# Batch 0's input norm, transposes and K and V products in two halves of two tiles

## What was changed

Batch 0's input norm becomes two norms of two tiles each, with semaphore counts of their own. VectorE applies tiles 0 and 2, ScalarE tiles 1 and 3. Transposes, evacuations and K and V products of tiles 0 and 1 come before those of tiles 2 and 3. K and V weights are loaded from ScalarE's queue, mats and the second half of x move up in SyncE's queue, and V's high part is made by ScalarE instead of VectorE. One filler product less runs at the start. In VectorE's list the bias of tile 0 now stands before the second half's low part, and the bias of tile 1 behind it.

```diff
-        WARM_START, WARM_Y = 13, 3
+        WARM_START, WARM_Y = 12, 3
...
-            load_x(0)
-            sp.dma_start(w_att[:, :, D_MODEL:2 * D_MODEL], w_qkvo[:, :, D_MODEL:2 * D_MODEL]).then_inc(wk_in, 16)
+            load_x(0, range(1))
             sp.dma_start(mats[:, :], c_mats).then_inc(mats_in, 16)
-            sp.dma_start(w_att[:, :, 2 * D_MODEL:QKV], w_qkvo[:, :, 2 * D_MODEL:QKV]).then_inc(wv_in, 16)
+            load_x(0, range(1, 2))
...
-            inverse_root(0)
+            inverse_root(LN_IN[0], slice(0, 2))
             pool.wait_ge(wkH_ready, 1)
             nc.gpsimd.tensor_tensor(wL[:, :, D_MODEL:2 * D_MODEL], w_att[:, :, D_MODEL:2 * D_MODEL],
                                     wH[:, :, D_MODEL:2 * D_MODEL], ALU.subtract).then_inc(wkL_ready, 1)
+            inverse_root(LN_IN[1], slice(2, TILES))
             pool.wait_ge(wqH_ready, 1)
...
-            inverse_root(1)
+            inverse_root(LN_IN[2])
...
-            turn(y_sb, 0, BANK_TURNED_Y, halves(y_front, y_back, 0), yT_psum, wide=True)
+            turn(y_sb, 0, BANK_TURNED_Y, [(y_front, 1), (y_back, 1), (y_front, 2), (y_back, 2)], yT_psum, range(2), wide=True)
             warm(WARM_Y)
-            keys_values(0, range(TILES))
+            keys_values(0, range(2))
+            turn(y_sb, 0, BANK_TURNED_Y, [(y_front, 1), (y_back, 1), (y_front, 2), (y_back, 2)], yT_psum, range(2, TILES),
+                 wide=True)
+            keys_values(0, range(2, TILES))
             queries(0, range(1))
...
+            act.dma_start(w_att[:, :, D_MODEL:2 * D_MODEL], w_qkvo[:, :, D_MODEL:2 * D_MODEL]).then_inc(wk_in, 16)
+            act.dma_start(w_att[:, :, 2 * D_MODEL:QKV], w_qkvo[:, :, 2 * D_MODEL:QKV]).then_inc(wv_in, 16)
             act.wait_ge(setup_pool, 1)
             nc.scalar.activation(scratch[:, :], neg_half[:, :], ACT.Relu)
             act.wait_ge(wk_in, 16)
             nc.scalar.copy(wH[:, :, D_MODEL:2 * D_MODEL], w_att[:, :, D_MODEL:2 * D_MODEL]).then_inc(wkH_ready, 1)
-            ln_apply(0, y_sb[:, 0], rows(x_sb, 0), y_back)
-            out_turned(zH, 0, BANK_TURNED_Y, yT_psum, yH_ready, wide=True)
+            act.wait_ge(wv_in, 16)
+            nc.scalar.copy(wH[:, :, 2 * D_MODEL:QKV], w_att[:, :, 2 * D_MODEL:QKV]).then_inc(wvH_ready, 1)
+            ln_apply(LN_IN[0], y_sb[:, 0], rows(x_sb, 0), y_back, range(1, 2))
+            out_turned(zH, 0, BANK_TURNED_Y, yT_psum, yH_ready, wide=True, parts=range(1))
+            ln_apply(LN_IN[1], y_sb[:, 0], rows(x_sb, 0), y_back, range(3, TILES))
+            out_turned(zH, 0, BANK_TURNED_Y, yT_psum, yH_ready, wide=True, parts=range(1, 2))
             act.wait_ge(wq_in, 16)
...
-            ln_stats(0, rows(x_sb, 0), lambda t: dve.wait_ge(x_in[0][t // 2], 16))
-            ln_apply(0, y_sb[:, 0], rows(x_sb, 0), y_front)
-            dve.wait_ge(wv_in, 16)
+            for n, pair in ((LN_IN[0], FRONT), (LN_IN[1], BACK)):
+                take_stats(n, rows(x_sb, 0), pair, lambda t: dve.wait_ge(x_in[0][t // 2], 16))
+                variance(n, pair)
+            ln_apply(LN_IN[0], y_sb[:, 0], rows(x_sb, 0), y_front, FRONT, range(1))
+            dve.wait_ge(wvH_ready, 1)
             v_cols = slice(2 * D_MODEL, QKV)
-            v = own(nc.vector.tensor_copy(wH[:, :, v_cols], w_att[:, :, v_cols]))
-            dve.wait_ge(dve_local, v)
             nc.vector.tensor_tensor(wL[:, :, v_cols], w_att[:, :, v_cols], wH[:, :, v_cols],
                                     ALU.subtract).then_inc(wvL_ready, 1)
-            low_turned(0, BANK_TURNED_Y, yH_ready, yL_ready, wide=True)
+            low_turned(0, BANK_TURNED_Y, yH_ready, yL_ready, range(1), wide=True)
+            ln_apply(LN_IN[1], y_sb[:, 0], rows(x_sb, 0), y_front, BACK, range(2, 3))
+            dve.wait_ge(bias_in, 16)
+            keys_values(0, range(1))
+            low_turned(0, BANK_TURNED_Y, yH_ready, yL_ready, range(1, 2), wide=True)
+
             def x1_here(t):
                 dve.wait_ge(x_in[1][t // 2], 16)
 
-            take_stats(1, rows(x_sb, 1), FRONT, x1_here)
-            dve.wait_ge(bias_in, 16)
-            keys_values(0, range(1))
-            take_stats(1, rows(x_sb, 1), BACK, x1_here)
+            take_stats(LN_IN[2], rows(x_sb, 1), FRONT, x1_here)
             keys_values(0, range(1, 2))
-            variance(1)
-            ln_apply(1, y_sb[:, 1], rows(x_sb, 1), y_front)
+            take_stats(LN_IN[2], rows(x_sb, 1), BACK, x1_here)
+            variance(LN_IN[2])
+            ln_apply(LN_IN[2], y_sb[:, 1], rows(x_sb, 1), y_front)
             keys_values(0, range(2, TILES))
```

More of the change, by code:

```diff
@@ L33 @@
 GROUP = CHUNKS // W_GROUPS
-NORMS = 4 * BATCHES
-LN_ATT, LN_X1, LN_MOE = (2, 4), (3, 5), (6, 7)
+NORMS = 4 * BATCHES + 1
+LN_IN = (0, 1, 2)
+LN_ATT, LN_X1, LN_MOE = (3, 5), (4, 6), (7, 8)
 LN_EPS = 1e-5
@@ L197, in attention_moe_kernel @@
         wkL_ready = sem("wkL_ready")
+        wvH_ready = sem("wvH_ready")
         wvL_ready = sem("wvL_ready")
@@ L268, in _, with load_x @@
         def _(sp):
-            def load_x(b):
+            def load_x(b, halves=range(2)):
                 rows = x[b].rearrange("(t p) d -> p t d", p=P)
-                for n in range(2):
+                for n in halves:
                     tiles = slice(2 * n, 2 * n + 2)
                     sp.dma_start(x_sb[:, b, tiles], rows[:, tiles]).then_inc(x_in[b][n], 16)
-            load_x(0)
-            sp.dma_start(w_att[:, :, D_MODEL:2 * D_MODEL], w_qkvo[:, :, D_MODEL:2 * D_MODEL]).then_inc(wk_in, 16)
+            load_x(0, range(1))
             sp.dma_start(mats[:, :], c_mats).then_inc(mats_in, 16)
-            sp.dma_start(w_att[:, :, 2 * D_MODEL:QKV], w_qkvo[:, :, 2 * D_MODEL:QKV]).then_inc(wv_in, 16)
+            load_x(0, range(1, 2))
             sp.dma_start(bias_sb[:, :], bias_rows.partition_broadcast(P)).then_inc(bias_in, 16)
@@ L303, in _, with inverse_root @@
             pool.wait_ge(setup_pool, 1)
-            def inverse_root(n):
+            def inverse_root(n, tiles=slice(0, TILES)):
                 pool.wait_ge(ln_var, n + 1)
-                nc.gpsimd.tensor_tensor(rstd[:, n, :], vareps[:, n, :], neg_half[:, :], ALU.pow).then_inc(ln_rstd, 1)
+                nc.gpsimd.tensor_tensor(rstd[:, n, tiles], vareps[:, n, tiles], neg_half[:, tiles],
+                                        ALU.pow).then_inc(ln_rstd, 1)
             def low_gu(c, j, s):
@@ L384, in halves, with turn @@
                 return [(front, 2 * b + 1), (front, 2 * b + 2), (back, 2 * b + 1), (back, 2 * b + 2)]
-            def turn(src, b, first, ready, psum_sem, wide=False):
-                for t in range(TILES):
+            def turn(src, b, first, ready, psum_sem, tiles=range(TILES), wide=False):
+                for t in tiles:
                     pe.wait_ge(*ready[t])
@@ L399, in turn_rows @@
                 read = (1, 1, 3, 3) if WIDE[b] else (1, 1, 2, 3)
-                turn(y_sb, b, 4 * b, [(o_ready, TILES * b + n + 1) for n in read], oT_psum, WIDE[b])
+                turn(y_sb, b, 4 * b, [(o_ready, TILES * b + n + 1) for n in read], oT_psum, wide=WIDE[b])
             def queries(b, parts=range(KD)):
@@ L652, in _, with out_turned @@
         def _(act):
-            def out_turned(dst, b, first, psum_sem, ready, wide=False):
-                for n in range(2):
+            def out_turned(dst, b, first, psum_sem, ready, wide=False, parts=range(2)):
+                for n in parts:
                     act.wait_ge(psum_sem, KD * b + n + 1)
@@ L662, in center, with ln_apply @@
                     nc.scalar.activation(dst[:, t, :], src[t], ACT.Identity, bias=shift[:, n, t:t + 1]).then_inc(ready, 1)
-            def ln_apply(n, dst, src, ready):
+            def ln_apply(n, dst, src, ready, tiles=BACK):
                 act.wait_ge(shift_ready, n + 1)
-                for t in BACK:
+                for t in tiles:
                     nc.scalar.activation(dst[:, t, :], src[t], ACT.Identity, bias=shift[:, n, t:t + 1],
@@ L763, in _ @@
             keys(0, range(2))
-            ln_apply(1, y_sb[:, 1], rows(x_sb, 1), y_back)
+            ln_apply(LN_IN[2], y_sb[:, 1], rows(x_sb, 1), y_back)
             keys(0, range(2, TILES))
@@ L868, in take_stats, with variance @@
                     stats_at[n, t] = own(nc.vector.bn_stats(stats[:, n, t, :], tiles[t]))
-            def variance(n):
-                for t in range(TILES):
+            def variance(n, which=range(TILES)):
+                for t in which:
                     dve.wait_ge(dve_local, stats_at[n, t])
@@ L875, in variance @@
                 dve.wait_ge(dve_local, v)
-                nc.vector.tensor_scalar(vareps[:, n, :], mv[:, n, :, 1], LN_EPS, None, ALU.add).then_inc(ln_var, 1)
+                r = slice(which[0], which[-1] + 1)
+                nc.vector.tensor_scalar(vareps[:, n, r], mv[:, n, r, 1], LN_EPS, None, ALU.add).then_inc(ln_var, 1)
             def ln_stats(n, tiles, ready=None):
@@ L880, in ln_stats, with ln_apply @@
                 variance(n)
```

(7 more changed lines are left out.)

## The program it belongs to

```python
x = L0_attn_x                                   # 2 batches x 512 tokens x 256, float32
x = x + _layernorm(attention(_layernorm(x)))    # linear attention, 16 heads
x = x + _layernorm(moe(_layernorm(x)))          # 32 experts, the best 8 per token

# attention: y is the normed x
Q = relu(y @ Wq.T + bq) * decay
K = relu(y @ Wk.T + bk) * decay
V = y @ Wv.T + bv
KV, Ksum = K.T @ V, K.sum()                     # per head
out = (Q @ KV) / (Q . Ksum + 1e-6) @ Wo.T + bo
```

## The kernel as it stood

| what | value |
|---|---|
| time, median of 3 runs | 269.33 us |
| span of the profiled execution | 265.9 us |
| TensorE (PE) busy | 251.5 us, 95% |
| VectorE (DVE) busy | 175.9 us, 66% |
| ScalarE (ACT) busy | 135.2 us, 51% |
| GpSimd (POOL) busy | 123.5 us, 46% |
| TensorE busy in the first 6 us / from 6 to 10 us / from 10 to 16 us | 4.81 / 2.57 / 6.00 us |

### One profiled run, no edit

How to read it: one execution, slowest core, us unless ns; L and a number is a source line. 1 busy time by engine, 2 the same in 40 slices (tenths; PEclk the granted TensorE clock), 3 DMA queues, 4 the chain that set the end, 5 groups by cost and what they waited for, 6 DMA issues and landing times.

```text
span 265.9 us, 3788 instructions
## 1 busy us (share of the span) xinstructions
PE 251.5 (95%) x1156; PEld 201.6 (76%) x1156; DVE 175.9 (66%) x363; ACT 135.2 (51%) x265; POOL 123.5 (46%) x113
## 2 busy tenths in 40 slices
PE   8799989999999799999999999999999999999980
PEld 2687868777888687877887778888888888888760
DVE  3966877777699663876565547875455565565655
ACT  3463443765645654744547755554553545535421
POOL 2311331134655555237556353657555566555511
PEclk9999999999999999999999999999999999999997
DMA  6999910000000000000000000110000000000002
GB/s 201 305 423 427 420 78 2 0 0 1 2 0 1 0 0 2 0 0 0 0 0 0 4 0 0 43 41 0 0 0 0 0 0 0 0 0 0 0 0 79
DMA packets 5165, 13.50 MB, mean 51 GB/s; under 512 B 961, under 2 KB 4161, under 8 KB 4385
## 3 DMA queue, kind: packets, MB, share of 16 engines
q1 hardware_dynamic: 5152, 13.35, 13.1%
HBM read 12.30 MB, written 1.05 MB: 50 GB/s over the span
## 4 chain that ended last, share of the span: by engine, by line
PE 68%; DVE 16%; ACT 6%; issue 5%; POOL 1%; DMA 1%; DVEq 0%; POOLq 0%; ACTq 0%
PE psum L378 39%; PE psum L367 27%; DVE glu L1043 4%; DVE glu L1047 2%; DVE x_sb L900 2%; ACT glu L722 2%; PE psum L393 2%; DVE stats L868 2%; DVE rest L1030 1%; DMA x_sb<-in_x 1%; ACT split L695 1%; ACT guH L690 1%; POOL rstd L308 1%; DVE y_sb L888 1%; ACT split L728 1%
## 5 line engine op out<-in xcount | busy, mean ns | idle before, releaser
L312 POOL TENSOR_TENSOR guL<-w_raw,guH 128x512 fp32r<-128x512 f32 x48 | 62.5, 1303 | 94.6 <-ACT guH L690 94.6
L378 PE MATMUL psum<-zH,guH 128*128 128x512 f32 x192 | 75.8, 395 | 0.3 <-POOL guL L312 0.3
L367 PE MATMUL psum<-split 128*128 128x512 f32 x288 | 74.3, 395 | 0.5 <-ACT split L728 0.5
L378 PE MATMUL psum<-zH,guL 128*128 128x512 f32 x192 | 74.8, 389 | 0.0
L728 ACT CAST split<-glu 128x512 fp32r<-128x512 f32 x48 | 29.8, 621 | 68.4 <-DVE glu L1047 66.0
L367 PEld LDWEIGHTS psum<-split 128*128 128x128 f32 x288 | 53.9, 188 | 12.7 <-issue 0.9
L316 POOL TENSOR_TENSOR split<-w_raw,split 128x256 fp32r<-128x256 f32 x48 | 50.0, 1042 | 20.8 <-ACT split L695 20.8
L378 PE MATMUL psum<-zL,guH 128*128 128x512 f32 x192 | 59.2, 389 | 0.0
L1037 DVE TENSOR_TENSOR split<-glu,split 128x512 fp32r<-128x512 f32 x48 | 33.5, 699 | 29.9 <-ACT split L728 29.7
L378 PEld LDWEIGHTS psum<-zH,guH 128*128 128x128 f32 x192 | 36.0, 188 | 8.7 <-POOL guL L312 0.7
L378 PEld LDWEIGHTS psum<-zL,guH 128*128 128x128 f32 x192 | 36.0, 188 | 7.6
(11 more groups left out here) (105 smaller groups left out, 202.9 us busy)
## 6 DMA issues: line engine op xcount, KB each, us to landing
w_raw<-in_ffn_w SPq DMA_DIRECT2D x6, 1536.0 KB, 17.0
x_sb<-in_x SPq DMA_DIRECT2D x4, 256.0 KB, 3.8
w_att<-in_w_qkvo SPq DMA_DIRECT2D x4, 256.0 KB, 4.5
out<-att SPq DMA_DIRECT2D x8, 128.0 KB, 1.8
bias_sb<-in_bias_rows SPq DMA_DIRECT2D x1, 384.0 KB, 4.9
sel<-in_c_sel SPq DMA_DIRECT2D x1, 192.0 KB, 5.2
mats<-in_c_mats SPq DMA_DIRECT2D x1, 132.0 KB, 4.2
gw_sb<-in_gate_w SPq DMA_DIRECT2D x1, 32.0 KB, 5.1
```

The source lines that it names most:

```text
L312: nc.gpsimd.tensor_tensor(guL[:, j, :], w_raw[:, c, 0:GU], guH[:, j, :], ALU.subtract).then_inc(guL_ready, 1)
L367: return nc.tensor.matmul(dst, lhs, rhs, start=start, stop=stop)
L378: mm = nc.tensor.matmul(dst, a, right[second], start=start and n == 0, stop=stop and n == last)
```

## Expected

TensorE waits on batch 0's input chain, then on VectorE's order: the 1.3 us head start is spent there, leaving TensorE 0.5 to 0.9 us later after the state products. Forecast 269.9 us, range 267.9 to 271.4.

## Timing with the edit

Run time went up by 1.8%.

The kernel became slower: 273.77 us (median of 4 runs, 273.01 to 274.7) against 269.37 us before (267.66 to 269.44), a ratio of 1.0183 with a 95% interval of 1.0151 to 1.0215 (the ratios are taken over all the runs and are not the quotients of the medians). Most runs of the kernel before take either about 267.9 us, at a mean granted clock of 0.990 to 0.995, or about 269.4 us, at 0.987 to 0.989, so that its median differs between the three comparisons of this document (269.37, 267.95 and 269.45 us) and ratios compare better than times.

What follows compares the result with a forecast made beforehand.

Steps and rivals of the forecast that it cites:

- The first K and V product should start near 8.5 us instead of 9.8, about 1.3 us earlier.: Batch 0's input: two tiles' statistics less and one evacuation of some 0.55 us instead of two bring the first product forward.
- A second overlap of VectorE's apply with GpSimd's subtract: Batch 0's norm: VectorE's first apply, 1.31 us beside GpSimd's 1.26 us subtract, was expected to overlap again.
- A hole of about 0.6 us: After tiles 0 and 1, TensorE transposes the second half and awaits its evacuation; tile 2 starts near 12.4 us.
- tile 3 behind tile 1's bias: Tile 3 reuses tile 1's bank, so waits for its bias on VectorE: about 14.5 us, 14.05 before.
- batch 1's norm and the states behind that: Batch 1's power starts nearer 15.7 than 14.15 us; apply, biases and state products follow, TensorE 0.5 to 0.9 us later.
- The other way that was named: Strongest way to the other side: VectorE reaches tile 1's bias in time, the head start survives, about 268.2 us.
- The later stages pass on: After the state products: TensorE's delay of 0.5 to 0.9 us is passed on by the later stages.

Runs made afterwards that it cites:

- run 19: No single run: the unchanged kernel before, run 19 times in one comparison; six took 267.68 to 267.98 us, eleven 269.17 to 269.73, two 270.82 and 271.53.

## Looking back

### Why the prediction was wrong

The kernel was forecast at 269.9 us, within 267.9 to 271.4, as about unchanged; it took 273.77 us, a ratio of 1.0183 to before. **The main cause is the moved loads.** With K's and V's weights on ScalarE's queue and mats (the constants that the transposes read) ahead, the second half of batch 0's x landed at 7.78 us instead of before 4.7 us. VectorE and ScalarE held the first half's applies behind this load and behind V's, TensorE idled 3.0 us, and then its clock fell to half. The kernel before with the moved loads alone took 273.02 us (ratio 1.0181, the whole change 1.0183); the change with the loads, and V's copy that hangs on them, put back took 269.92 us (ratio 1.006). That 1.006 is the smaller part, the cost of the division itself.

The delay can be followed at TensorE's stations, the groups of its products (start times in us, from the profiled executions; tile 1's products end where what follows them starts):

| station | before | change | change, loads put back | moved loads alone |
|---|---|---|---|---|
| first K and V product | 9.79 | 10.93 | 9.28 | 13.88 |
| end of tile 1's products | 12.69 | 15.19 | 12.13 | 17.08 |
| tile 2 | 12.69 | 16.55 | 13.49 | 17.08 |
| tile 3 | 14.05 | 18.44 | 15.38 | 18.44 |
| state products | 17.64 | 22.71 | 19.65 | 22.03 |
| products of queries and states | 20.82 | 25.99 | 22.92 | 25.21 |
| span | 265.9 | 271.2 | 268.0 | 270.3 |

In the changed kernel the 5.17 us at the last station come as 1.14 us (later start), 1.36 us (tiles 0 and 1 take 4.26 instead of 2.90 us, mostly at half clock), 1.36 us (the second half's transposes and the wait for their evacuation), 0.53 us (tile 3 waits for tile 1's bias), 0.68 us (states behind the late biases) and 0.10 us. With the loads put back the first two terms are -0.51 and -0.05 us, and the others the same to 0.01 us: 2.10 us. The loads' part is thus 3.07 us of 5.17 in the profiled executions. The two parts do not add: the loads alone cost 4.39 us at that station, where the undivided norm has to wait for all of x, and the rest of the change on top of them 0.78 us more.

Point by point:

- *"The first K and V product should start near 8.5 us instead of 9.8, about 1.3 us earlier."* This is the step that failed most. The sum had no term for the landing of x's second half, although the change puts 132 KB of mats and 512 KB of weights ahead of it, and it passed over the order of the lists: the first half was not let through alone, as its applies stand behind the second half's statistics and behind V's copy. Measured: 10.93 us, 2.4 us later than forecast. Moving the applies ahead, with the loads as they were, brought the product to 10.07 us. Even with the loads put back it started at 9.28 us, because V's weights land near 7.3 us and VectorE's split of them follows, its copy stretched from 0.41 to 1.13 us beside GpSimd's subtract: half a microsecond was to be had, not 1.3.
- *The clock* was no term of the sum. It fell to 0.50 after 3.0 us without work, and tiles 0 and 1, mostly under it, took 1.36 us more. In a variant with six more fillers one run in which it fell took 273.41 us at a mean clock of 0.986, and three at 0.994 took 270.63 to 271.51 us.
- *A second overlap of VectorE's apply with GpSimd's subtract.* Wrong in the changed kernel: the subtract ran from 5.64 to 6.91 us while VectorE waited, and the apply at 8.95 us took 0.41 us. Where the first half's apply was moved ahead of the second half's statistics, an overlap came, though not in the apply: the shift (the small VectorE instruction ahead of the applies) took 1.21 us, where it takes 0.15 us elsewhere. With the moved loads alone it is there too: a shift that takes 0.16 us elsewhere took 1.22 us beside the subtract. The Trainium skill (SBUF — State Buffer, Who interferes with whom) has VectorE instructions with two inputs in SBUF contend with a GpSimd instruction that reads SBUF; this shift has such inputs (mv and rstd), and the 1.22 us agree.
- *A hole of about 0.6 us, tile 3 behind tile 1's bias, batch 1's norm and the states behind that.* Right in kind, as the change with the loads put back shows: a wait of 0.77 us for zH, 0.53 us more ahead of tile 3, batch 1's power at 16.55 us (forecast 15.7), 0.68 us more up to the states. The sum had put the cost of division at 1.8 to 2.2 us (0.5 to 0.9 us net of a gain of 1.3 us); it measured 2.66 us (1.36 for the second half's transposes and their evacuation, then 0.53, 0.68 and 0.09), and the gain 0.56 us. The other way that was named, VectorE reaching tile 1's bias in time, did not come: tile 3 waited for that bias with the loads moved and with them put back.
- *"The later stages pass on" the delay.* Right: 5.17 us at 26 us are 5.3 us in the span.

The Trainium skill (DMA: Bandwidth & Descriptors, Issuing engines are not separate DMA queues) says that transfers issued from different engines run on the same DMA engines and interleave, and that issuing from several saves only the time of issuing. The runs agree: with mats put back behind x but K and V still on ScalarE's queue, x's second half was issued at about 1.2 us as before and yet used at 5.71 us instead of 4.68; in the whole change its issue moved by 0.5 us, to 1.74, and its landing by more than 3 us.

That landings go by the bytes issued ahead is inferred from four arrangements; which transfer's packets delayed which was not traced. Nor was it shown why the clock fell in one run of a kernel and not in another. In the eight profiled executions it fell in the four in which TensorE had stood idle for 2.26 to 5.58 us ahead of the first transposes and held in the four with 0.16 to 1.43 us, but mean clocks differ between runs of one kernel too, so that idling is not shown to be the whole cause.

### What to carry to other kernels

A load moved to a second queue still competes with those of the first; list the bytes issued ahead of the load that the first product waits for, across all queues, and put that load first. Before dividing a stage into halves, see that every engine's list lets the first half through ahead of any wait that belongs to the second, and that the engine that evacuates the first products has nothing else ahead of them. Before counting on an earlier start, look for the next input that lands behind it: here V's weights came at 7.3 to 7.9 us in each trace in which an engine waited for them.

### What was not expected of the hardware

Neither of two disturbances was large by itself, but together they were: x's second half was used at 4.68 us with neither mats ahead nor the weights on the second queue, 0.85 us later with the first, 1.03 us later with the second, and 3.12 us later with both (2.4 to 3.5 us in four traces with the same loads). The issue times fit this: mats ahead moved the issue of x's second half from about 1.2 to 1.74 us, behind V's at 1.40 us, so that with both, V's 256 KB came ahead of it as well.

TensorE's clock differed between runs of one kernel. The kernel before, run 19 times in one comparison, had six runs of 267.68 to 267.98 us at a mean clock of 0.992 to 0.995, eleven of 269.17 to 269.73 us at 0.987 to 0.989, and two of 270.82 and 271.53 us at 0.977: about 1.5 us between the first two groups. Where in the span the clock was lower in the unprofiled runs is not known. The changed kernel had 0.979 to 0.985 in all four of its runs.
